# First LayerNorm's factor spread by four block-diagonal matmuls, y emptied by ScalarE, the order of work rewritten

## The chip, the cores and the metric

One core of one Trainium2 chip runs the whole kernel in one launch. The metric is the device time in microseconds. The engines are named as in the profile: PE (TensorE, matmuls), DVE (VectorE), ACT (ScalarE), POOL (GpSimd) and SP (SyncE, which here only issues transfers). Each runs its own list of instructions in order and waits on semaphores.

## What is computed

The input x is 4 x 32 x 512 x 512, fp32. Two layers follow each other. The first adds to x a 5x5 convolution of its group norm. The second, where the change lies, works on 8x8 windows:

```python
x = x + _L1_conv_ref(_gn(x), ...)          # wins: windows of 8x8 pixels, C = 32 channels
y = _layernorm(wins, pn_g, pn_b)           # over the 32 channels
a = _fastkan(y regrouped to rows of 16, k1...)   # along one window axis
d = _fastkan(y regrouped to rows of 16, k2...)   # along the other
e = _fastkan(y, k3...)                     # over the 32 channels
z = _fastkan(a + d + e, k4...)
out = z + wins

def _fastkan(x, ln_g, ln_b, ws, wb, bb):
    ln = _layernorm(x, ln_g, ln_b)
    basis = exp(-((ln[..., None] - GRID) / DENOM) ** 2)      # 8 grid points
    return basis.reshape(...) @ ws.T + silu(x) @ wb.T + bb
```

## The kernel before, in words

Phase 1 (to about 1860 us of the span) does the first layer and leaves its result and the second group norm's numbers in DRAM. Phase 2 does the second layer in 128 tiles of 16 image rows, each a tile of 128 partitions x 2048 fp32 (32 channels by 4 groups of rows). The change touches phase 2 alone.

Each of the five LayerNorms of a tile (p is the first, whose output is y; then a, d, e, z) goes through the PSUM tile `ln` (4 banks): `centre` (32 small matmuls that subtract the mean, `tiles` at L1169), a `move` by ACT to the tile `u` (L843; p has none), `deviation` (ACT squares into `sq`, L836 and L839), `variance` (PE, L1194), `root` (ACT: logarithm, then exponential, L847 and L849, giving `rstd`), `spread_out` (PE spreads `rstd` over the channels into `ln`: L1205 for p, L1209 for the others) and `apply` (DVE multiplies: L1037 for p, L1040 for the others). For p, `sum_y` (PE) then forms y in `ln`, and `evacuate_y` (DVE, L1049) takes it to the SBUF tile `y` with its bias. `ln` is used by one step at a time: `ring` on PE waits until the reader of the last step has finished.

Each of the four fastkan parts (order a, d, z, e on the engines) sums into the other PSUM tile `acc`. ACT makes two of the eight Gaussians, the anchors, with `square` (L814) and `power` (L819), and a ratio with `ratios` (L825). DVE makes the other six as a chain of products (`product`, L1081: anchor x ratio, x ratio, x ratio), in three buffers `prod`, each free again when PE has used it. PE's `basis` adds each Gaussian times its weights (L1169, 32 passes of 32x32). `base` adds silu(x) times its weights (L1250, 4 matmuls of 128x128, 8 passes), L1260 adds biases or the residual. Then DVE empties `acc`: `evacuate_a` (L1013), `transpose_out` for d (L1065), `evacuate_z` (L1008, adds a and d into z), `evacuate_out` (L1017, adds the residual). Only after that may basis 0 of the next part start (`acc_free`).

The transfers regroup data through DRAM. SP stores y and loads it as `yd0` (transposed on DVE to `yd`, L1057) and `ya`, stores a and d and loads them back as `ad_a` and `ad_d`, loads x and the residual input `fo`, and stores the result. `ya` and a's result share a buffer, so do `yd0`, d's result and `ad_d`, and z and `ad_a`. Each of SP's steps begins with `gate`, a wait that holds up everything behind it.

The order is written out by hand in one `body(t, fresh)` per engine. One body handles steps of tiles t-2 to t+2, and for most of the loop it runs as a hardware loop, one body a turn on DVE, ACT and SP, four a turn on PE. Bodies of tiles that don't exist are cut short (`live`). Before phase 2's loop DVE builds the weights in `setup` (from L943), on which PE and ACT wait (`w_ready`).

Of the kernel before, what the change touches and what calls it, by code (L numbers as in the profile page):

```python
# [12 lines left out]
P = 128  # L13
# [3 lines left out]
NB = 8  # L17
# [462 lines left out]
def phase2(nc, ctx, y0, gn2, cols, rows, ident_in, out, B, H, W, NT, TB):  # L480
# [41 lines left out]
    spread_w = sb("spread_w", 256)  # L522
    one = sb("one", 32)
# [99 lines left out]
    def _(sp):  # L623
# [153 lines left out]
        def body(t, fresh):  # L777
            if live(t - 1):
                store_a(t - 1)
            if live(t):  # L780
                load_ya(t)
            if live(t - 2):
                load_fo(t - 2)
            if live(t - 1):
                store_d(t - 1)
                load_ad_d(t - 1)
                load_ad_a(t - 1)
            if live(t - 2):
                store_result(t - 2)
            if live(t + 2):  # L790
                load_x(t + 2)
            if live(t + 1):
                store_y(t + 1)
                load_yd0(t + 1)
# [5 lines left out]
    def _(act):  # L800
# [43 lines left out]

        def root(name, t):
# [23 lines left out]
        def body(t, fresh):  # L869
            if fresh:  # L870
                before[0] = ("p", t)
            if live(t - 1):
                deviation("a", t - 1)
                root("a", t - 1)
            if live(t - 2):
                square("e", t - 2, 1)
            if live(t - 1):
                deviation("d", t - 1)
            if live(t - 2):
                power("e", t - 2, 1)  # L880
            if live(t - 1):
                square("a", t - 1, 0)
                ratios("a", t - 1)
                power("a", t - 1, 0)
                square("a", t - 1, 1)
                move("e", t - 1)
                power("a", t - 1, 1)
                root("d", t - 1)
            silus(t - 1)
            if live(t - 1):  # L890
                square("d", t - 1, 0)
                ratios("d", t - 1)
                power("d", t - 1, 0)
            if live(t - 2):
                move("z", t - 2)
                deviation("z", t - 2)
# [4 lines left out]
            if live(t - 1):  # L901
                power("d", t - 1, 1)
                deviation("e", t - 1)
                root("e", t - 1)
            if live(t - 2):
                square("z", t - 2, 0)
                ratios("z", t - 2)
                power("z", t - 2, 0)
                square("z", t - 2, 1)
                power("z", t - 2, 1)  # L910
            if live(t + 1):
                deviation("p", t + 1)
            if live(t):
                move("d", t)
            if live(t - 1):
                square("e", t - 1, 0)
            if live(t):
                move("a", t)
            if live(t - 1):
                ratios("e", t - 1)  # L920
                power("e", t - 1, 0)
            if live(t + 1):
                root("p", t + 1)
# [6 lines left out]
    def _(dve):  # L930
# [11 lines left out]
        def setup():  # L942
# [124 lines left out]
        def product(name, t, p):  # L1067

            n = seq(name, t)
            k = PRODUCTS[p]  # L1070
            slot = p % 3
            if p == 0:
                dve.wait_ge(ratio_ready, n + 1)
            if k - 1 in ANCHORS:
                src = anchor[ANCHORS.index(k - 1)]
                dve.wait_ge(anchor_ready, NA * n + ANCHORS.index(k - 1) + 1)
            else:
                src = prod[(p - 1) % 3]
                dve.wait_ge(prod_ready, NP * n + p)
            wait(dve, basis_used, NB * n + PRODUCTS[p - 3] + 1 if p >= 3 else NB * (n - 1) + PRODUCTS[p + NP - 3] + 1)  # L1080
            STT(out=prod[slot][:, :], in0=ratio[name][:, :], scalar=RATIO_MAX, in1=src[:, :], op0=ALU.min,  # L1081
                op1=ALU.mult).then_inc(prod_ready, 1)

        def body(t, fresh):
            if live(t - 2):
                product("e", t - 2, 2)
            if live(t - 1):
                apply("a", t - 1)
            if live(t - 2):
                product("e", t - 2, 3)  # L1090
                product("e", t - 2, 4)
                product("e", t - 2, 5)
            if live(t - 1):
                product("a", t - 1, 0)
                product("a", t - 1, 1)
            if live(t - 2):
                evacuate_z(t - 2)
            if live(t - 1):
                product("a", t - 1, 2)
                apply("d", t - 1)  # L1100
                product("a", t - 1, 3)
                product("a", t - 1, 4)
            if live(t):
                evacuate_y(t)
            if live(t - 1):
                product("a", t - 1, 5)
            if live(t + 1):
                normalise_x(t + 1)
            if live(t - 1):
                product("d", t - 1, 0)  # L1110
                evacuate_a(t - 1)
                product("d", t - 1, 1)
                product("d", t - 1, 2)
# [5 lines left out]
            if live(t):  # L1119
                transpose_yd(t)  # L1120
# [3 lines left out]
            if live(t - 2):  # L1124
                product("z", t - 2, 0)
            if live(t - 1):
                transpose_out(t - 1)
# [12 lines left out]
            if live(t + 1):  # L1140
                apply("p", t + 1)
# [5 lines left out]
    def _(pe):  # L1147
# [128 lines left out]
        def body(t, fresh):  # L1276
            if fresh:
                last[0] = (logged["d"], t)
            if live(t - 1):
                basis("a", t - 1, 0)  # L1280
                spread_out("d", t - 1)
                basis("a", t - 1, 1)
                basis("a", t - 1, 2)
                basis("a", t - 1, 3)
            if live(t):
                sum_y(t)
            if live(t - 1):
                basis("a", t - 1, 4)
# [3 lines left out]
            if live(t - 2):  # L1292
                centre("z", t - 2)
            if live(t - 1):
                basis("a", t - 1, 7)
            if live(t - 2):
                variance("z", t - 2)
            if live(t - 1):
                basis("d", t - 1, 0)
                basis("d", t - 1, 1)  # L1300
            if live(t - 2):
                spread_out("z", t - 2)
            if live(t - 1):
                basis("d", t - 1, 2)
                variance("e", t - 1)
                basis("d", t - 1, 3)
                basis("d", t - 1, 4)
                spread_out("e", t - 1)
                basis("d", t - 1, 5)
                basis("d", t - 1, 6)  # L1310
                others_d(t - 1)
                basis("d", t - 1, 7)
            if live(t + 1):
                centre("p", t + 1)
            if live(t):
                centre("d", t)
            if live(t - 2):
                basis("z", t - 2, 0)
                basis("z", t - 2, 1)
            if live(t):  # L1320
                centre("a", t)
            if live(t - 2):
                basis("z", t - 2, 2)
                basis("z", t - 2, 3)
            if live(t + 1):
                variance("p", t + 1)
            if live(t - 2):
                basis("z", t - 2, 4)
                basis("z", t - 2, 5)
# [6 lines left out]
            if live(t + 1):  # L1336
                spread_out("p", t + 1)
            if live(t - 1):
                basis("e", t - 1, 0)
                basis("e", t - 1, 1)  # L1340
                basis("e", t - 1, 2)
            if live(t):
                spread_out("a", t)
            if live(t - 1):
                basis("e", t - 1, 3)
            if live(t):
                centre("e", t)
            if live(t - 1):
                basis("e", t - 1, 4)
                basis("e", t - 1, 5)  # L1350
                basis("e", t - 1, 6)
                others_e(t - 1)
                basis("e", t - 1, 7)
            if live(t):
                variance("d", t)
# [111 lines left out]
```

## Time and profile before

| | us |
|---|---|
| median of 3 runs | 14348.55 |
| lowest and highest | 14331.51, 14349.67 |
| the profiled execution | 14295.39 |
| its span on the core | 14293.7 |

The page gives each engine's busy time and the span cut into slices; phase 2 fills the last 35 of its 40 slices evenly, so one period of the loop, seen in the timelines, stands for all. Of a group of instructions the profile tells the busy time, the mean length of one, the idle time of its engine just before it, and what ended that.

### The profile page before, as it was taken

The numbers are of one execution on the slowest core, as the hardware profiler recorded it, in microseconds if no ns is written. First come the engines' busy times: TensorE is split into PE (matmuls) and PEld (weight loads), VectorE is DVE, ScalarE is ACT, GpSimd is POOL, SyncE is SP. The second block draws the span as 40 slices with busy tenths as digits, with TensorE's granted clock in tenths as the row PEclk, the third lists the DMA queues.
The fourth block names the chain that finished last, engine by engine and source line by source line (L and its number), as shares of the span: only waits on it lengthen the run. The fifth ranks groups of instructions, "written<-read, shape, count | busy, mean of one in ns | idle before, by whom it ended". The sixth has DMA issues, their size and how long they took to land.

```text
span 14293.7 us, 492192 instructions
## 1 busy us (share of the span) xinstructions
PE 11794.8 (83%) x213450; PEld 4832.0 (34%) x213450; DVE 11090.8 (78%) x8285; ACT 9764.3 (68%) x6405; POOL 702.6 (5%) x1160
## 2 busy tenths in 40 slices
PE   6666658888888888888888888888888888888887
PEld 2333323333333333333333333333333333333333
DVE  3444448888888888888888888888888888888887
ACT  4555537777767777777777777767767777776776
POOL 3333300000000000000000000000000000000000
PEclk8888869999999999999999999999999999999999
DMA  6555535554454545455545454555455445454554
GB/s 161 158 161 166 159 76 109 113 119 109 107 114 113 109 107 120 111 110 109 120 111 111 108 120 109 107 114 113 108 108 115 109 106 119 111 112 106 115 112 93
DMA packets 796555, 1663.28 MB, mean 116 GB/s; under 512 B 178225, under 2 KB 178578, under 8 KB 745458
## 3 DMA queue, kind: packets, MB, share of 16 engines
q1 hardware_dynamic: 737394, 1499.36, 47.4%
q0 software_dynamic: 57344, 134.33, 2.6%
q8 instruction: 1795, 29.41, 0.9%
q14 instruction: 22, 0.18, 0.0%
HBM read 961.66 MB, written 671.10 MB: 114 GB/s over the span
## 4 chain that ended last, share of the span: by engine, by line
PE 59%; DVE 15%; issue 6%; ACT 4%; DMA 2%; SPq 1%; DVEq 0%; ACTq 0%
PE acc L1169 26%; PE acc L1250 12%; PE ln L1205 7%; DVE prod L1081 7%; PE ln L1169 5%; PE ln L1194 4%; PE ln L1209 4%; DVE uz L1040 2%; DVE z L1008 2%; DVE ua L1040 2%; PE acc L1260 2%; DMA gs<-gtab 2%; ACT sq L836 2%; DVE ya L1013 1%; ACT sq L839 1%
## 5 line engine op out<-in xcount | busy, mean ns | idle before, releaser
L1081 DVE SCALAR_TENSOR_TENSOR prod<-ratio,prod 128x2048 f32<-128x2048 f32 x2048 | 4676.4, 2283 | 131.4 <-PE acc L1169 7.6
L1081 DVE SCALAR_TENSOR_TENSOR prod<-ratio,anchor 128x2048 f32<-128x2048 f32 x1024 | 2339.1, 2284 | 99.1 <-PE acc L1169 69.9
L1169 PE MATMUL acc<-prod,cst 32*32 32x512 f32 x49152 | 2068.5, 604 | 214.1 <-DVE prod L1081 208.7
L819 ACT ACTIVATE anchor<-anchor 128x2048 f32<-128x2048 f32 x1024 | 1943.5, 1898 | 4.1
L814 ACT ACTIVATE anchor<-ua,shift 128x2048 f32<-128x2048 f32 x256 | 511.0, 1996 | 1322.4 <-DVE ua L1040 1322.4
L428 PE MATMUL pc<-X,gband 32*32 32x512 f32 x24320 | 1144.1, 686 | 290.8 <-DVE Y L353 209.1
L1194 PE MATMUL ln<-sq,s 128*32 128x256 f32 (+1 forms) x9216 | 749.8, 439 | 628.7 <-ACT sq L839 396.0
L1169 PEld LDWEIGHTS acc<-prod,cst 32*32 32x32 f32 x49152 | 851.3, 104 | 996.7 <-issue 794.5
L1205 PE MATMUL ln<-rstdp,spread_w 32*32 32x512 f32 x4096 | 1155.4, 600 | 2.7 <-ACT rstdp L849 1.6
L353 DVE SCALAR_TENSOR_TENSOR Y<-smap,nrm,pc 128x512 f32<-128x512 f32 (+1 forms) x768 | 529.1, 741 | 789.0 <-PE pc L428 789.0
L1169 PE MATMUL acc<-prod,wa 32*32 32x512 f32 x24576 | 1042.6, 627 | 51.0 <-DVE prod L1081 50.2
L1169 PE MATMUL acc<-prod,wd 32*32 32x512 f32 x24576 | 1015.7, 643 | 34.6 <-issue 34.3
L1169 PE MATMUL acc<-anchor,cst 32*32 32x512 f32 x16384 | 941.4, 675 | 18.4 <-ACT anchor L819 8.3
L1037 DVE TENSOR_TENSOR xt<-xt,ln 128x2048 f32<-128x2048 f32 x128 | 292.8, 2287 | 839.8 <-PE ln L1205 839.8
L244 ACT ACTIVATE junk<-Y 128x2048 f32<-128x2048 f32 (+1 forms) x192 | 366.9, 1911 | 816.2 <-DVE Y L353 808.5
L428 PEld LDWEIGHTS pc<-X,gband 32*32 32x32 f32 x24320 | 513.1, 111 | 812.5 <-issue 697.5
L207 POOL DMA_DIRECT2D y<-Y x1152 | 684.9, 595 | 1160.0 <-DVE Y L353 1019.8
L1194 PEld LDWEIGHTS ln<-sq,s 128*32 128x32 f32 x9216 | 270.8, 114 | 1269.3 <-issue 1158.9
L1169 PE MATMUL acc<-anchor,wa 32*32 32x512 f32 x8192 | 406.3, 632 | 276.6 <-DVE z L1008 185.2
L847 ACT ACTIVATE rstdd<-ln,eps 128x256 f32<-128x256 f32 x256 | 121.3, 474 | 692.1 <-PE ln L1194 692.1
L1169 PEld LDWEIGHTS acc<-prod,wa 32*32 32x32 f32 x24576 | 413.2, 106 | 499.7 <-issue 412.6
L1017 DVE SCALAR_TENSOR_TENSOR fo<-fo,gr,acc 128x2048 f32<-128x2048 f32 x128 | 300.4, 2347 | 362.8 <-PE acc L1169 362.8
(175 smaller groups left out, 18260.9 us busy)
## 6 DMA issues: line engine op xcount, KB each, us to landing
xt<-y SPq DMA_DIRECT2D x512, 256.0 KB, 4.2
ysc<-y SPq DMA_DIRECT2D x1024, 128.0 KB, 2.9
yd<-ysc SPq DMA_DIRECT2D x256, 512.0 KB, 4.2
ya<-ysc SPq DMA_DIRECT2D x512, 256.0 KB, 4.6
asc<-ya SPq DMA_DIRECT2D x512, 256.0 KB, 4.6
dsc<-yd SPq DMA_DIRECT2D x256, 512.0 KB, 3.7
yd<-dsc SPq DMA_DIRECT2D x1024, 128.0 KB, 4.4
z<-asc SPq DMA_DIRECT2D x1024, 128.0 KB, 7.4
```

Source lines behind the costliest of these rows:

```text
L207: pool.dma_start(dst, src).then_inc(y_stored[k], 16)
L353: nc.vector.scalar_tensor_tensor(out=Y[k % NY][0:np_, u, :], in0=smap[0:np_, 2 * r + q % 2, :], scalar=nrm[k % 2][0:np_, 0:1], in1=pc[(FIR ...
L428: ins = nc.tensor.matmul(pc[(first_bank + q) % 6][32 * j:32 * j + 32, :], wt[32 * q:32 * q + 32, dx, :], src[32 * q:32 * q + 32, slot, dx: ...
L814: A(anchor[i][:, :], u[name][:, :], ACT.Square, bias=shift[:, 4 * IDX[name] + i:4 * IDX[name] + i + 1]).then_inc(exponent_ready, 1)
L819: A(anchor[i][:, :], anchor[i][:, :], ACT.Exp, scale=-1.0).then_inc(anchor_ready, 1)
L1040: STT(out=u[name][:, :], in0=u[name][:, :], scalar=gain[:, IDX[name]:IDX[name] + 1], in1=flat(), op0=ALU.mult, op1=ALU.mult).then_inc(u_re ...
L1081: STT(out=prod[slot][:, :], in0=ratio[name][:, :], scalar=RATIO_MAX, in1=src[:, :], op0=ALU.min, op1=ALU.mult).then_inc(prod_ready, 1)
L1169: ins = MM(dst[32 * j:32 * j + 32, q, :], weights[32 * q:32 * q + 32, :], src[32 * q:32 * q + 32, 512 * j:512 * j + 512], start=start, sto ...
L1194: ins = MM(ln[g:g + 32, 0, 0:n], MEANS[name][:, 32 * h:32 * h + 32], sq[:, 512 * a + n * h:512 * a + n * h + n], start=(h == 0), stop=(h = ...
L1205: ins = MM(ln[g:g + 32, b, :], spread_w[g:g + 32, 32 * b:32 * b + 32], rstd[name][g:g + 32, :], start=True, stop=True, skip_group_check=True)
L1209: ins = MM(ln[:, a, 256 * h:256 * h + 256], spread_w[g:g + 32, P * h:P * h + P], rstd[name][g:g + 32, :], start=True, stop=True, skip_grou ...
L1250: ins = MM(acc[:, j, :], square_w[name][:, :], sil[name][:, 512 * j:512 * j + 512], start=False, stop=False, skip_group_check=True)
```

## The change

- `spread_out("p")`: instead of four 32x32 matmuls for each group of 32 partitions (16 in all), four matmuls with 128x128 weights, one for each of the four banks of `ln`. Their weights, `spread_p`, are block-diagonal and are built in `setup` from `spread_w` with a memset and 16 small copies.
- y is emptied by ACT (`ACT.Identity` with the bias) instead of DVE. It no longer waits for `s_ready["e"]`, since ACT itself made that silu earlier in its list. ACT also gets a function `evacuate_a`, which no body calls; a stays with DVE.
- `product` waits by another formula for its buffer, which gives the same numbers.
- The bodies of all five lists are reordered, mostly so that e's last bases and products, and the spread of p, come early in the next body, before `basis("a", 0)`. The steps of a tile stay the same. The matmuls of the base parts stay, as do the transfers, but SP's order is another.

```diff
+    spread_p = sb("spread_p", 4 * P)
...
         def body(t, fresh):
+            if live(t):
+                store_y(t)
             if live(t - 1):
                 store_a(t - 1)
             if live(t):
+                load_yd0(t)
                 load_ya(t)
             if live(t - 2):
                 load_fo(t - 2)
...
-            if live(t - 2):
-                store_result(t - 2)
             if live(t + 2):
                 load_x(t + 2)
-            if live(t + 1):
-                store_y(t + 1)
-                load_yd0(t + 1)
+            if live(t - 2):
+                store_result(t - 2)
...
+        def evacuate_y(t):
+            act.wait_ge(y_summed, t + 1)
+            if not known(t) or t >= 1:
+                act.wait_ge(centred["e"], t)
+                act.wait_ge(y_stored, 128 * t)
+            A(y[:, :], flat(), ACT.Identity, bias=part("bp")).then_inc(y_ready, 1)
...
+            step(nc.vector.memset(spread_p[:, :], 0.0))
...
+            for a in range(4):
+                for q in range(4):
+                    g = slice(32 * q, 32 * q + 32)
+                    step(nc.vector.tensor_copy(spread_p[g, P * a + 32 * q:P * a + 32 * q + 32], spread_w[g, 32 * a:32 * a + 32]))
...
-            wait(dve, basis_used, NB * n + PRODUCTS[p - 3] + 1 if p >= 3 else NB * (n - 1) + PRODUCTS[p + NP - 3] + 1)
+            wait(dve, basis_used, NB * n + PRODUCTS[p - 3] + 1 if p >= 3 else NB * (n - 1) + PRODUCTS[range(p, NP, 3)[-1]] + 1)
...
                 if name == "p":
-                    for b in range(4):
-                        ins = MM(ln[g:g + 32, b, :], spread_w[g:g + 32, 32 * b:32 * b + 32], rstd[name][g:g + 32, :], start=True, stop=True,
-                                 skip_group_check=True)
+                    ins = MM(ln[:, a, :], spread_p[:, P * a:P * a + P], rstd[name][:, :], start=True, stop=True, skip_group_check=True)
```

The new lists of one body in the middle of the loop (T is t; numbers are those of product and basis, with tiles t-1 for a, d, e and t-2 for z unless said):

```
DVE  product a1, apply d, evacuate_z(T-2), product a2, apply p(T), product a3 a4 a5 d0 d1, evacuate_a, product d2,
     apply z, product d3 d4, normalise_x(T+1), product d5, apply e, product z0, transpose_yd(T), transpose_out,
     product z1 z2 z3 z4, residual_weights, product z5 e0 e1, evacuate_out(T-2), apply a(T), product e2 e3 e4 e5, a0(T)
PE   variance d, basis e6(T-2), others_e(T-2), spread d, basis e7(T-2), spread p(T), basis a0 a1 a2, centre z,
     basis a3 a4, sum_y(T), basis a5 a6, others_a, basis a7, variance z, spread z, basis d0 d1 d2, variance e,
     basis d3, spread e, basis d4 d5 d6, others_d, centre p(T+1), basis d7, variance p(T+1), basis z0 z1 z2,
     centre d(T), basis z3 z4 z5, centre a(T), basis z6, others_z, variance a(T), basis z7, spread a(T),
     basis e0 e1, centre e(T), basis e2 e3 e4 e5
ACT  evacuate_y(T), square d1, root z, deviation e, power d1, root e, square z0, ratios z, power z0, square z1,
     deviation p(T+1), power z1, root p(T+1), square e0, move d(T), ratios e, power e0, move a(T), deviation a(T),
     square e1, root a(T), deviation d(T), power e1, square a0(T), move e(T), ratios a(T), power a0(T),
     square a1(T), root d(T), power a1(T), silus of a, e, d (T) and z (T-1), square d0(T), move z(T-1),
     ratios d(T), power d0(T), deviation z(T-1)
SP   store_y(T), store_a, load_yd0(T), load_ya(T), load_fo(T-2), store_d, load_ad_d, load_ad_a, load_x(T+2),
     store_result(T-2)
```

## Rows read from the trace of the kernel before

**Rows 1.** The page, part 1: busy us, share of the span, instructions

```profile
PE 11794.8 (83%) x213450; PEld 4832.0 (34%) x213450; DVE 11090.8 (78%) x8285; ACT 9764.3 (68%) x6405; POOL 702.6 (5%) x1160
```

**Rows 2.** One line of the kernel, L1017: duration min/median/max, first and last start

```profile
L1017 DVE SCALAR_TENSOR_TENSOR fo<-fo,gr,acc x128: 2346/2347/2349, 2169.1 to 14284.1; 128x2048 f32<-128x2048 f32 x128
```

**Rows 3.** Stretches: length, busy us (instructions), granted clock, DMA share, GB/s

```profile
2264.50:14093.30 11828.80, 10175.15 (x180731) 4122.07 (x180729) 9957.46 (x5058) 8467.93 (x5553) 0.00 (x0) 0.95 0.50 111
...
7924.80:8023.90 99.10, 83.72 (x1468) 33.66 (x1464) 80.69 (x41) 68.45 (x45) 0.00 (x0) 0.95 0.49 108
...
8119.40:8214.50 95.10, 82.12 (x1468) 33.49 (x1464) 80.66 (x41) 68.80 (x45) 0.00 (x0) 0.95 0.51 112
```

**Rows 4.** Groups on DVE, four periods (7829.2 to 8214.5): busy, mean ns, idle before

```profile
L1017 DVE SCALAR_TENSOR_TENSOR fo<-fo,gr,acc 128x2048 f32<-128x2048 f32 x4 | 9.4, 2347 | 11.4 <-PE acc L1169 11.4
...
L1037 DVE TENSOR_TENSOR xt<-xt,ln 128x2048 f32<-128x2048 f32 x4 | 9.1, 2286 | 24.5 <-PE ln L1205 24.5
L1003 DVE TENSOR_SCALAR xt<-xt,gs 128x2048 f32<-128x2048 f32 x4 | 5.4, 1346 | 4.7 <-DMA gs<-gtab 4.7
```

**Rows 5.** Groups on PE in the same four periods

```profile
L1205 PE MATMUL ln<-rstdp,spread_w 32*32 32x512 f32 x128 | 35.3, 589 | 0.0
...
L1250 PE MATMUL acc<-sila,square_wa 128*128 128x512 f32 x32 | 14.8, 605 | 0.0
```

**Rows 6.** Timeline of PE: start, length, instruction, count [idle before, releaser]

```profile
8027.83 1.78 PE L1169 MATMUL acc<-anchor,wa 32*32 32x512 f32 x32 [3.06 <-issue]
...
8038.85 1.15 PE L1169 MATMUL acc<-prod,wa 32*32 32x512 f32 x32 [0.68 <-DVE prod L1081]
...
8048.92 1.93 PE L1194 MATMUL ln<-sq,s 128*32 128x256 f32 x16 [3.01 <-ACT sq L839]
...
8057.62 1.07 PE L1194 MATMUL ln<-sq,s 128*32 128x256 f32 x16 [1.63 <-DVE uz L1040]
...
8091.79 7.54 PE L1205 MATMUL ln<-rstdp,spread_w 32*32 32x512 f32 x29
...
8122.13 1.15 PE L1169 MATMUL acc<-anchor,wa 32*32 32x512 f32 x32 [1.90 <-DVE z L1008]
```

**Rows 7.** Timeline of DVE, same period

```profile
8034.01 2.28 DVE L1081 SCALAR_TENSOR_TENSOR prod<-ratio,anchor 128x2048 f32<-128x2048 f32 x1
8036.42 2.29 DVE L1081 SCALAR_TENSOR_TENSOR prod<-ratio,prod 128x2048 f32<-128x2048 f32 x1
8038.63 2.34 DVE L1049 TENSOR_SCALAR y<-ln,cst 128x2048 f32<-128x2048 f32 x1
```

**Rows 8.** Timeline of ACT, same period

```profile
8019.37 1.86 ACT L843 ACTIVATE ue<-ln 128x2048 f32<-128x2048 f32 x1
...
8025.78 1.28 ACT L853 ACT_TABLE_LOAD   x1
...
8035.70 2.01 ACT L814 ACTIVATE anchor<-ud,shift 128x2048 f32<-128x2048 f32 x1
```

**Rows 9.** Timeline of SP's queue, same period: start and length of the issue

```profile
8036.56 2.95 SPq L691 DMA_DIRECT2D xt<-y  x4
...
8041.35 4.50 SPq L713 DMA_DIRECT2D ysc<-y  x8
8048.62 0.89 SPq L726 DMA_DIRECT2D yd<-ysc  x2
8050.21 3.33 SPq L733 DMA_DIRECT2D asc<-ya  x4
...
8094.65 4.67 SPq L775 DMA_DIRECT2D result<-fo  x8
```

**Rows 10.** Transfers of that period: KB each, median us from issue to landing

```profile
yd<-ysc SPq DMA_DIRECT2D x2, 512.0 KB, 4.3
...
z<-asc SPq DMA_DIRECT2D x8, 128.0 KB, 8.0
```

**Rows 11.** Timeline of DVE in the setup of phase 2

```profile
1905.59 0.78 DVE L996 COPY square_wa<-wa 32x32 f32<-32x32 f32 x4
```

More of the change, by code:

```diff
@@ L843, in move, with evacuate_a @@
             A(u[name][:, :], flat(), ACT.Copy).then_inc(moved[name], 1)
+        def evacuate_y(t):
[4 more added lines that the diff above has]
+            A(y[:, :], flat(), ACT.Identity, bias=part("bp")).then_inc(y_ready, 1)
+        def evacuate_a(t):
+            act.wait_ge(basis_used, used("a", t))
+            A(ao[:, :], acc[:, :, :].rearrange("p a w -> p (a w)"), ACT.Identity, bias=part("ca")).then_inc(ao_ready, 1)
         def root(name, t):
@@ L870, in body @@
             if fresh:
[L871 to L874, printed above, removed]
-            if live(t - 2):
[L876 to L896, printed above, removed]
+                before[0] = ("z", t - 2)
+            if live(t):
+                evacuate_y(t)
             if live(t - 1):
@@ L915, in body @@
             if live(t - 1):
-                square("e", t - 1, 0)
+                ratios("e", t - 1)
+                power("e", t - 1, 0)
             if live(t):
                 move("a", t)
+                deviation("a", t)
             if live(t - 1):
[L920 to L923, printed above, removed]
+                square("e", t - 1, 1)
+            if live(t):
+                root("a", t)
+                deviation("d", t)
+            if live(t - 1):
+                power("e", t - 1, 1)
+            if live(t):
+                square("a", t, 0)
+                move("e", t)
+                ratios("a", t)
+                power("a", t, 0)
+                square("a", t, 1)
+                root("d", t)
+                power("a", t, 1)
+            silus(t)
+            if live(t):
+                square("d", t, 0)
+            if live(t - 1):
+                move("z", t - 1)
+            if live(t):
+                ratios("d", t)
+                power("d", t, 0)
+            if live(t - 1):
+                deviation("z", t - 1)
         act.wait_ge(w_ready, 1)
@@ L1139, in body @@
                 evacuate_out(t - 2)
-            if live(t + 1):
-                apply("p", t + 1)
+            if live(t):
+                apply("a", t)
+            if live(t - 1):
+                product("e", t - 1, 2)
+                product("e", t - 1, 3)
+                product("e", t - 1, 4)
+                product("e", t - 1, 5)
+            if live(t):
+                product("a", t, 0)
         setup()
@@ L1277, in body @@
             if fresh:
[L1278 removed]
+                last[0] = (moved["e"], t)
+            if live(t - 1):
+                variance("d", t - 1)
+            if live(t - 2):
+                basis("e", t - 2, 6)
+                others_e(t - 2)
+            if live(t - 1):
+                spread_out("d", t - 1)
+            if live(t - 2):
+                basis("e", t - 2, 7)
+            if live(t):
+                spread_out("p", t)
             if live(t - 1):
                 basis("a", t - 1, 0)
[L1281 removed]
                 basis("a", t - 1, 1)
                 basis("a", t - 1, 2)
+            if live(t - 2):
+                centre("z", t - 2)
+            if live(t - 1):
                 basis("a", t - 1, 3)
+                basis("a", t - 1, 4)
             if live(t):
@@ L1311, in body @@
                 others_d(t - 1)
+            if live(t + 1):
+                centre("p", t + 1)
+            if live(t - 1):
                 basis("d", t - 1, 7)
             if live(t + 1):
-                centre("p", t + 1)
+                variance("p", t + 1)
+            if live(t - 2):
+                basis("z", t - 2, 0)
+                basis("z", t - 2, 1)
+                basis("z", t - 2, 2)
             if live(t):
@@ L1348, in body @@
             if live(t - 1):
+                basis("e", t - 1, 2)
+                basis("e", t - 1, 3)
                 basis("e", t - 1, 4)
                 basis("e", t - 1, 5)
[L1351 to L1355, printed above, removed]
         def unrolled():
```

71 lines of the change are left out of this document (24 added, 47 removed).

## The prediction, made before the changed kernel was run

> **What bounds the kernel now.** I read four views. First the page's busy times: no engine is busy for more than 83% of the span [rows 1], so what sets the time is how work is handed from engine to engine. Second, the repetition: the residual is added once a tile, 128 times between 2169.1 and 14284.1 us [rows 2], so a period is (14284.1 - 2169.1) / 127 = 95.4 us and the loop is some 12.1 ms of the span. The stretch of 124 periods [rows 3] gives for one period: PE 82.1, DVE 80.3, ACT 68.3 us busy. DVE, the busiest in real work (PE's busy time includes half-rate matmuls, below), is idle 15.1 us a period. Third, where DVE waits in four periods [rows 4]: 24.5 / 4 = 6.1 us before the multiplication by the first LayerNorm's spread factor (L1037), 11.4 / 4 = 2.9 us before the residual (L1017), 4.7 / 4 = 1.2 us for x; the rest is at ud, uz, z and the outward transposes. Fourth, PE's timeline at those places: the sixteen small matmuls of L1205 run for 8.8 us (35.3 / 4) [rows 5], start after start, right before DVE's longest wait [rows 6], and ACT then stands still until `ua` is multiplied. PE also waits itself, 1.9 to 3.1 us at a time, and after such waits its matmuls are seen at half rate: the variance sum takes 1.93 us after an idle of 3.01 and 1.07 us otherwise [rows 6]. The granted clock is 0.95 in the stretch, that is 2.4 GHz with short falls to 1.2; a period with a longer fall costs 99.1 instead of 95.1 us [rows 3]. So the bound is a ring: DVE waits for PE, then ACT for DVE, then PE for both.
>
> **The spread of the first factor.** Removed: 16 matmuls of 32x32 weights (32 passes), busy 35.3 / 4 = 8.8 us [rows 5], which is also what DVE sees of them. Added: 4 matmuls with 128x128 weights and 512 columns, the very shape of the base part at L1250, whose 8 passes are busy 14.8 / 4 = 3.7 us [rows 5]. DVE gets the factor 8.8 - 3.7 = 5.1 us sooner. PE itself saves less, because the end of the old spread ran beside the next basis, at most one basis of 1.15 us [rows 6]: between 4.0 and 5.1, and I take 4.7. The weights are mostly zeros, which no row says is cheaper or dearer. Starts 0.23 us apart (7.54 us less one matmul, over 28 steps) show the old ones running one behind another, though they use four separate squares of the array.
> The Trainium skill (TensorE: Matmul & The Clock Gate, Part 3) has matmuls in different row groups run together, 3.07 times as fast for four. By that rule the old form would have cost 8.8 / 3.07 = 2.9 us and the new one would lose 0.8 us a period; the row of before decides against it, since four matmuls in a row go to the same square.
>
> **y emptied by ScalarE.** DVE loses L1049, 2.34 us busy, of which 0.07 overlap the next start (a product of 2.28 starts its successor after 2.21) [rows 7]: 2.27. ACT gets one 128x2048 pass out of PSUM: not shown with a bias; between 1.86 (the same copy without bias) and 2.01 us (a square with a bias) [rows 8]. I take 1.9; ACT goes from 68.3 to 70.2 us. The other bound is two table loads of 1.28 us around it [rows 8], 4.5 us in all.
> The Trainium skill (ScalarE: Activation LUTs, Table sets) has identity in every table set, so it would ask for no load; no row of before shows Identity here.
>
> **The new order, walked.** DVE's floor is 80.3 - 2.3 = 78.0 us busy. A product that reads the one before it starts 2.41 us after it instead of 2.21, that is 0.12 after its end [rows 7]; ten such gaps a period are 1.2. Floor: 79.2. For the stalls that remain I walked one period of the new lists by hand with these durations: product 2.21/2.41, apply and emptying 2.26, basis or centring 1.12 and base 3.63 (1.15 and 3.7 less the overlap with what follows), variance 1.08 and the small spreads, also 16 matmuls of 256 columns, the same, spread of the first factor 3.63, ACT pass 1.8 to 1.9 [rows 5 to 8], handover 0.15 to 0.3. Time 0 is the second product of a.
> - PE has basis 6 and the base part of e, and the addition of d, done at 1.3, spreads d by 2.3, uses product 7 of e by 3.5 and spreads the first factor by 7.1. DVE: second product of a to 2.2, waits 0.3, apply d, empty z, third product, apply p at 9.3. Its 6.1 us wait is gone, because two instructions now stand where it stood idle and the spread is 5.1 us shorter.
> - Basis a0 to a2 run 7.4 to 10.8. Centring z waits for apply p (11.6), ends at 12.9; ACT moves uz by 15.0, makes d's ratio and first anchor by 18.8; the first product of d could start at 18.4 and waits 0.5. y is summed by 16.4, emptied by ACT 20.3 to 22.3. Basis a7 ends at 23.4; emptying a waits 0.2.
> - d: spread z 25.8 to 26.9, bases d0 to d2, variance and spread of e by 34.3, base d by 42.3, basis d7 44.5; the outward transposes start at 45.3 and wait for nothing.
> - z: z0 starts at 48.0 after the transposes, base z ends at 63.0, basis z7 at 65.2. DVE is free at 64.0 and waits 1.3 for the residual (before: 2.9). Apply a, products of e, first of a, and the next round begins at about 81.5 with PE and ACT where they stood at time 0.
> Stalls: 0.3 + 0.5 + 0.2 + 1.3 = 2.3. In one period of four PE's loop turns, seen as an idle of 3.06 instead of 1.90 us [rows 6]: 1.2 / 4 = 0.3 more; and 0.4 for uneven handovers. **Period: 79.2 + 2.3 + 0.3 + 0.4 = 82.2 us.** PE has then 82.1 - 4.7 = 77.4 busy, less the half-rate part (2 or 3 us), about 75; its longest idle in the walk is 1.5 us, half of that after which rows 6 show half rate, so I expect a clock near 1.0.
>
> **SP's queue.** Storing y now stands before storing a, loading yd0 behind it, and the result's store is the last, behind the x load, whose gate is the next tile's y sum. So after the y sum (16.2) SP issues x for 3.3 us, the result 4.7, y 4.5 [rows 9] (to 28.7; y has been ready since 22.3), a 3.3 (to 32.0), then yd0 for 0.9. It lands 4.3 us later in before; a longer landing, 8.0 us, is shown behind other transfers [rows 10]. So yd0 is there between 37.2 and 41, and DVE asks for it at 43.0: covered, by 2 to 6 us. x lands at 24 and is asked for at 34.6, so its wait of 1.2 goes; ya has over 10 us to spare. The same bytes in 82 us take the transfers' share from 0.50 to 0.58. If this cover fails, each us late is a us of the period, because DVE's whole list stands behind the transpose.
>
> **Setup** adds a memset and 16 copies of 32x32 on DVE before the weights are declared ready: 4 copies take 0.78 us [rows 11], so 3.3 us, once. The partial bodies at both ends are given no gain. Unused functions cost nothing.
>
> **Sum.** The profiled execution took 14295.4 us (span 14293.7); the median shown is 14348.55, 0.37% more. 127 x (95.4 - 82.2) = 1676; 14295.4 - 1676 + 3 = 12622 us, times 1.0037 is **12670 us**.
>
> **Rivals.**
> 1. Handovers stay rough and half-rate stretches remain. For it: before, a fall costs 4 us (99.1 against 95.1) and PE still has some eight waits a period. Against it: none is over 1.5 us in my walk. Period 82.2 + 4.3 = 86.5; 14295.4 - 127 x 8.9 + 3 = 13168, x 1.0037 = 13220 us.
> 2. The y path is late by SP's order: store, a's store and load take 3 us more than the walk's late bound, DVE stands 3 us. Period 85.2: 14295.4 - 127 x 10.2 + 3 = 13003, so 13050 us. For it: the result's megabyte now goes ahead of y's. Against it: transfers keep pace with their issue in rows 9.
> 3. ACT reloads tables around Identity: 2.6 us in the path y, root z, spread z, bases of d, apply z. Some 1.5 to 2.6 of it shows; period 84.5, 12960 us.
> 4. Slower than before: the same path as in 2, where DVE's in-order list stalls on the yd transpose. It decides from 13.2 us of stall, that is yd0 landing after 43 + 13.2 = 56, at least 15 us behind the late bound. For that all transfers from the result's store to the yd load, 13.4 us of issue in rows 9, would have to take twice as long. At 15 us of stall the period is 97.2: 14295.4 + 127 x 1.8 + 3 = 14527, so 14580 us.
> 5. Nothing moves: the ring is closed elsewhere, say by ACT's chain from apply a to the anchors, and the DVE idle only changes place. Period 95.4, 14350 us. Against it: ACT's longest idle ends by `ua`, which the walk reaches earlier.
>
> **Chances.** Forecast and its neighbourhood (12360 to 12950) 0.60; rival 1 0.20; rivals 2 and 3 together 0.13; rival 4 0.04; rival 5 0.03. The low end is DVE's floor with 0.6 us of stalls: 79.8, 14295.4 - 127 x 15.6 + 3 = 12317, so 12360 us. The high end is rival 1, 13220. Under 0.2% (about what a measurement tells from no change, 29 us) is left for two thirds of rival 5, the rest of it being a small gain. Faster 0.94, same 0.02, slower 0.04.
>
> **What would show it.** The period between residual additions at 82 us, DVE's busy share near 95%; the spread at 3.7 us, no wait before L1037; a wait of 1 to 2 us before the residual; no DVE wait ended by the yd load or by gs; Identity passes of 1.9 us and two table loads a period; clock 0.98 or more. It is wrong if PE's idle gaps stay at 3 us, if ACT ends the waits for ratios and anchors by more than 1 us each, or if the yd transpose waits for a DMA.

## The result, and the profile after

The changed kernel takes 12976.95 us (median; 12949.24 to 12997.69), the kernel before beside it 14343.54: a ratio of 0.9047, 95% interval 0.9029 to 0.9065. That is 9.5% faster; forecast were 12670 us and a range of 12360 to 13220. The profiled execution has a span of 12947.6 us.

The engines over the span, then the loop's stretch (length, busy us of PE, PEld, DVE, ACT, POOL, granted clock, DMA share, GB/s), then the line of the residual (compare [rows 1 to 3]):

```profile
PE 10943.2 (85%) x210378; PEld 4906.4 (38%) x210378; DVE 10814.8 (84%) x8174; ACT 9991.6 (77%) x6534; POOL 701.7 (5%) x1160
...
2213.00:12768.00 10555.00, 9382.60 (x177948) 4203.30 (x177928) 9699.02 (x4940) 8698.05 (x5685) 0.00 (x0) 0.97 0.56 125
...
L1038 DVE SCALAR_TENSOR_TENSOR fo<-fo,gr,acc x128: 2346/2348/2350, 2127.9 to 12938.0; 128x2048 f32<-128x2048 f32 x128
```

A period is (12938.0 - 2127.9) / 127 = 85.1 us, against 95.4 before and 82.2 forecast. The stretch holds 124 of them: for one, PE is busy 75.7, DVE 78.2, ACT 70.1 us. The gain is 10.3 us a period, 1305 us; the other 41 us of the span's 1346 lie before the first residual, which starts at 2127.9 instead of 2169.1 us.

Where DVE, ACT and PE wait, from 2298.1 to 12596.2 (121 periods), in the form of [rows 4, 5]:

```profile
L1102 DVE SCALAR_TENSOR_TENSOR prod<-ratio,prod 128x2048 f32<-128x2048 f32 x1927 | 4407.4, 2287 | 220.6 <-PE acc L1187 74.6
L1102 DVE SCALAR_TENSOR_TENSOR prod<-ratio,anchor 128x2048 f32<-128x2048 f32 x964 | 2204.3, 2287 | 125.7 <-ACT anchor L820 75.5 <-PE acc L1187 50.0
...
L1078 DVE STREAM_TRANSPOSE yd<-yd 128x1024 f32<-128x1024 f32 x240 | 284.1, 1222 | 43.0 <-DMA yd<-ysc 42.5
L1061 DVE SCALAR_TENSOR_TENSOR ud<-ud,gain,ln 128x2048 f32<-128x2048 f32 x121 | 284.1, 2348 | 167.6 <-PE ln L1225 164.5
...
L1038 DVE SCALAR_TENSOR_TENSOR fo<-fo,gr,acc 128x2048 f32<-128x2048 f32 x120 | 281.7, 2348 | 270.1 <-PE acc L1187 270.1
...
L1058 DVE TENSOR_TENSOR xt<-xt,ln 128x2048 f32<-128x2048 f32 x121 | 276.0, 2281 | 0.0
L1024 DVE TENSOR_SCALAR xt<-xt,gs 128x2048 f32<-128x2048 f32 x120 | 160.9, 1341 | 0.0
...
L851 ACT ACTIVATE y<-ln,cst 128x2048 f32<-128x2048 f32 x121 | 236.0, 1950 | 0.0
...
L1222 PE MATMUL ln<-rstdp,spread_p 128*128 128x512 f32 x968 | 444.3, 602 | 200.0 <-DVE ud L1061 200.0
```

The two waits that led the list before, for the spread (6.1 us a period) and for x (1.2), are gone. Left are 270.1 / 120 = 2.25 us before the residual, 167.6 / 121 = 1.39 before apply d, 1.04 before the products from an anchor, 1.82 before the other products, of which 1.2 are the gaps of dependent products, and 0.36 for yd0. The spread takes 444.3 / 121 = 3.7 us.

The periods are not alike. By the starts of L1038, every fourth is 89.1 us on average and the others 84.3. Nearly all the difference lies at two places on DVE: in the long periods it waits 3.6 us before apply d and 3.7 us before products, in the others 0.6 and 1.0 us. The residual waits 1.6 us in the long ones and 2.4 in the others. The timelines of a long period (PE, then DVE):

```profile
6999.33 1.68 PE L1212 MATMUL ln<-sq,s 128*32 128x256 f32 x16 [4.09 <-issue]
```

```profile
7003.13 2.29 DVE L1102 SCALAR_TENSOR_TENSOR prod<-ratio,prod 128x2048 f32<-128x2048 f32 x1 [3.77 <-PE acc L1187]
7008.92 2.35 DVE L1061 SCALAR_TENSOR_TENSOR ud<-ud,gain,ln 128x2048 f32<-128x2048 f32 x1 [3.50 <-PE ln L1225]
```

PE stands 4.09 us before variance d, the first matmul of its four-body loop, with nothing to wait for ("issue"; over the 29 turns of the stretch the mean is 3.6 us); DVE then waits 3.77 and 3.50 us. In the next period DVE's same two instructions wait 0 and 1.40. The turn of PE's loop is no longer beside a wait.

PE at three other places near there:

```profile
6986.07 2.02 PE L1187 MATMUL acc<-anchor,cst 32*32 32x512 f32 x32 [1.62 <-DVE fo L1038]
...
7011.66 3.67 PE L1222 MATMUL ln<-rstdp,spread_p 128*128 128x512 f32 x8 [1.73 <-DVE ud L1061]
...
7056.23 2.02 PE L1187 MATMUL acc<-anchor,cst 32*32 32x512 f32 x32 [2.98 <-DVE yd L1086]
```

The spread has to wait for apply d, since both use `ln`; and before z0 PE stands for 2.98 us, after which the basis takes 2.02 instead of 1.15 us: the half rate of [rows 6] is still there (granted clock 0.97, not 1.0). It follows shorter idles too: the first line shows e0 at 2.02 us after 1.62 us of idle, and of the 20 starts of z0 between 4000 and 5700 us 14 took 1.97 to 2.02 us, after idles of 0.83 to 3.12 us, and five took 1.15, after idles of 0.86 to 1.97. The last idle alone doesn't decide it.

### The profile page after: what moved, and what is told of

Read it like the earlier page. It is cut to its first block, busy times and chain, and to the rows that moved or that the text cites. A ratio compares the mean times of both kernels' runs of the same rounds, so it can differ in the third digit from the quotient of the medians.

```text
span 12947.6 us, 485603 instructions
## 1 busy us (share of the span) xinstructions
PE 10943.2 (85%) x210378; PEld 4906.4 (38%) x210378; DVE 10814.8 (84%) x8174; ACT 9991.6 (77%) x6534; POOL 701.7 (5%) x1160
## 4 chain that ended last, share of the span: by engine, by line
PE 56%; DVE 12%; issue 9%; SPq 4%; DMA 2%; ACT 2%; DVEq 0%; ACTq 0%
PE acc L1187 29%; PE acc L1266 11%; PE ln L1187 6%; PE ln L1222 4%; PE ln L1212 3%; DVE prod L1102 2%; DVE ud L1061 2%; DVE fo L1038 2%; PE ln L1225 2%; DMA yd<-ysc 2%; DVE yd L1086 2%; DVE uz L1061 2%; DVE yd L1078 2%; PE acc L1276 1%; ACT anchor L820 1%
## 5 line engine op out<-in xcount | busy, mean ns | idle before, releaser
L1187 PE MATMUL acc<-prod,cst 32*32 32x512 f32 x49152 | 2386.5, 645 | 34.9 <-issue 27.5
L1187 PEld LDWEIGHTS acc<-prod,cst 32*32 32x32 f32 x49152 | 897.5, 107 | 845.9 <-issue 666.9
L1187 PE MATMUL acc<-anchor,cst 32*32 32x512 f32 x16384 | 817.6, 675 | 448.0 <-DVE yd L1086 218.6
L1187 PE MATMUL acc<-prod,wa 32*32 32x512 f32 x24576 | 1008.5, 599 | 0.0
L1212 PE MATMUL ln<-sq,s 128*32 128x256 f32 (+1 forms) x9216 | 708.9, 419 | 353.9 <-ACT sq L837 149.8
L815 ACT ACTIVATE anchor<-ue,shift 128x2048 f32<-128x2048 f32 x256 | 510.9, 1996 | 255.4 <-PE acc L1187 252.6
L1222 PE MATMUL ln<-rstdp,spread_p 128*128 128x512 f32 x1024 | 474.7, 607 | 211.3 <-DVE ud L1061 209.8
L1187 PEld LDWEIGHTS acc<-prod,wa 32*32 32x32 f32 x24576 | 451.5, 103 | 387.7 <-issue 277.6
L837 ACT ACTIVATE sq<-ln 128x2048 f32<-128x2048 f32 x128 | 240.4, 1878 | 439.1 <-PE ln L1187 439.1
L1187 PEld LDWEIGHTS acc<-prod,wd 32*32 32x32 f32 x24576 | 427.8, 103 | 393.0 <-issue 300.8
L1038 DVE SCALAR_TENSOR_TENSOR fo<-fo,gr,acc 128x2048 f32<-128x2048 f32 x128 | 300.5, 2348 | 282.8 <-PE acc L1187 282.8
```

Of the source, the lines that this page charges most:

```text
L815: A(anchor[i][:, :], u[name][:, :], ACT.Square, bias=shift[:, 4 * IDX[name] + i:4 * IDX[name] + i + 1]).then_inc(exponent_ready, 1)
L1038: STT(out=fo[:, :], in0=fo[:, :], scalar=gr[:, 2:3], in1=acc[:, :, :].rearrange("p a w -> p (a w)"), op0=ALU.mult, op1=ALU.add).then_inc(o ...
L1187: ins = MM(dst[32 * j:32 * j + 32, q, :], weights[32 * q:32 * q + 32, :], src[32 * q:32 * q + 32, 512 * j:512 * j + 512], start=start, sto ...
L1212: ins = MM(ln[g:g + 32, 0, 0:n], MEANS[name][:, 32 * h:32 * h + 32], sq[:, 512 * a + n * h:512 * a + n * h + n], start=(h == 0), stop=(h = ...
L1222: ins = MM(ln[:, a, :], spread_p[:, P * a:P * a + P], rstd[name][:, :], start=True, stop=True, skip_group_check=True)
```

## Experiments

Ratios are to the kernel before, each with runs of that kernel on the same chip; differences are taken between ratios and turned into us by its 14340. Over 127 periods, 0.001 is 14.3 us, or 0.11 us a period. The intervals are about 0.002 to each side, so a difference of two ratios is known to some 0.0025, or 36 us.

**1. PE's list turned.** The five steps from `variance("d")` to `basis("e", 7)` go from the head of the body to its end, with t one higher.

```diff
-                last[0] = (moved["e"], t)
-            if live(t - 1):
-                variance("d", t - 1)
-            if live(t - 2):
-                basis("e", t - 2, 6)
-                others_e(t - 2)
...
+                last[0] = (u_ready["d"], t)
             if live(t):
                 spread_out("p", t)
```

> The changed kernel with PE's list turned: its body ends with variance d, basis e6, others_e, spread d, basis e7 and begins with spread p, where PE waits about 1.6 us for DVE's apply d in every period. Every fourth period of the changed kernel is 88 to 91 us instead of 83 to 85, and PE stands 4.1 us before variance d there. Theory A (the turn of PE's four-body loop, which stood before basis a0 and so beside an existing wait in the kernel of before, now stands where PE would not have waited): some 1.6 us of the 4.1 find cover, the long periods shrink by 1.5 to 3 us, 30 turns, so 45 to 90 us less than the changed kernel. Rival B (the long periods come from something else that recurs, such as the transfers): same time as the changed kernel, long periods stay at 88 to 91.

12969.02 us, ratio 0.9045 [0.9028, 0.9063]: no difference. Among the waits in its stretch (total, times, longest):

```profile
PE ln L1222 <- issue: 111.7, 29, 4.2
...
DVE xt L1058 <- PE ln L1222: 107.9, 29, 4.8
```

The 29 turns now cost 3.9 us each before the spread, where an ordinary period waits 1.6. So part is beside the old wait, but apply p, which waited for nothing, is late 3.7 us in each of these periods. Theory A had forecast 45 to 90 us less, and rival B no change, which is what came. The time alone thus speaks for B; the next run tells the two apart.

**2. Two bodies a turn.** `UNROLL = 2`.

> The changed kernel with two bodies a turn on PE instead of four: 61 turns instead of 30. Theory A: every second period is long by 4.8 us, 30 more of them, so 140 to 150 us more than the changed kernel. Rival B: the beat of four periods stays and the time moves by less than 30 us.

13052.47 us, ratio 0.9111 [0.9096, 0.9127]: 0.0064 or 92 us more, 3.0 us for each of the 31 added turns (61 instead of 30). Theory A had forecast 140 to 150 us, rival B under 30. Now long and short periods alternate (84.3, 87.7, 84.1, 88.9, 83.1, 88.7; the means are 87.8 and 85.0). The beat follows the turns: rival B is out, and Theory A was right in the cause and too high in the price.

**3. The result's store ahead of the x load.**

```diff
+            if live(t - 2):
+                store_result(t - 2)
             if live(t + 2):
                 load_x(t + 2)
-            if live(t - 2):
-                store_result(t - 2)
```

> The changed kernel with one swap on SP: store_result(t-2) ahead of load_x(t+2), as it was before the change, so that between the sum of y and y's store only the x load is issued. Theory C (the order on SP makes the yd0 load late): the waits of DVE for yd0, 43 us over 121 periods and about 1 us where they occur, go, and PE's wait before basis z0 (1.7 us a period, behind the transposes) shrinks: 40 to 130 us less than the changed kernel. Rival D (it only changes places with the next wait, for the residual): within 30 us of the changed kernel.

12941.78 us, ratio 0.9034 [0.9018, 0.9049], 0.0013 or 19 us below the changed kernel, within both intervals. DVE's waits for yd0 are gone from the list (no row), and PE's before z0 fell from 209.0 to 126.7 us in the same stretch (2213 to 12768 us), but the residual still waits 267.2 us (273.6 before), and DVE now waits 61.8 us for d's last basis before the outward transposes (3.9 before). Rival D: the wait was real, 0.36 us a period, and almost nothing hung on it.

**4. The old spread in the new order.**

```diff
-                    ins = MM(ln[:, a, :], spread_p[:, P * a:P * a + P], rstd[name][:, :], start=True, stop=True, skip_group_check=True)
+                    for b in range(4):
+                        ins = MM(ln[g:g + 32, b, :], spread_w[g:g + 32, 32 * b:32 * b + 32], rstd[name][g:g + 32, :], start=True, stop=True,
+                                 skip_group_check=True)
```

> The changed kernel with the old sixteen 32x32 matmuls for the first factor's spread, all else as changed. PE has 8.8 instead of 3.7 us there, with basis a0 behind it. Theory E (that place is on the path of the period): 4 to 5.1 us a period, 500 to 650 us more than the changed kernel, so about 13500 to 13600. Rival F (DVE near its floor covers part of it): 100 to 350 us more. The two together tell how much of the gain of 1370 us is the four matmuls' and how much the order's.

14642.07 us, ratio 1.0223 [1.0204, 1.0242]: slower than the kernel before. The spread is worth 0.1176 or 1686 us here, 13.3 us a period, more than twice what both theories allowed. Its PE timeline, and the stretch of that spread (columns as above):

```profile
7016.76 13.48 PE L1223 MATMUL ln<-rstdp,spread_w 32*32 32x512 f32 x29 [1.81 <-DVE ud L1061]
```

```profile
7016.80:7032.80 16.00, 16.00 (x63) 3.79 (x64) 3.93 (x2) 3.19 (x2) 0.00 (x0) 0.54 0.00 0
```

And the same sixteen matmuls in the kernel before:

```profile
8091.80:8100.60 8.80, 8.80 (x79) 2.76 (x64) 2.35 (x1) 5.58 (x4) 0.00 (x0) 1.00 0.72 137
```

In the new order they run at a granted clock of 0.54, nearly all at 1.2 GHz, and take 16.0 us, though PE has no idle in them; until basis a0 joins the last three, only one 32x32 square is at work. In the old order they run at 2.4 GHz. The 12.3 us between 16.0 and the 3.7 us of the four matmuls are nearly all of the 13.3.

**5. The new spread in the old order.** The kernel before, with the four matmuls of the diff and their setup only.

> The kernel of before with only the four block-diagonal matmuls (and their setup). In the old order the sixteen small matmuls took 8.8 us at a granted clock of 1.00, while in the changed order they took 16 us at 0.54 (the run with the old spread). Theory G (what the spread saves depends on the clock it meets, and here it is 8.8 - 3.7): DVE's wait before the multiplication shrinks from 6.1 to about 1 us, up to 5.1 us a period, 400 to 650 us less than before, 13700 to 13930. Rival H (the spread is worth 13 us a period wherever it stands, as in the run of the changed order): 1600 us less, 12700. The rest to the changed kernel, 700 to 950 us by G, is then the order's and y's.

13652.17 us, ratio 0.9545 [0.9527, 0.9564]: 0.0455, 652 us, 5.1 us a period, and DVE's wait before the multiplication is 133.3 / 116 = 1.1 us instead of 6.1. That is Theory G, 8.8 - 3.7. The rest of the change (order and y) then gives 0.0498, 714 us, 5.6 us a period.

**6. y by DVE in the new order.** ACT's `evacuate_y(t)` out, DVE's in between `product("a", t - 1, 4)` and `product("a", t - 1, 5)`.

> The changed kernel with y emptied by DVE as before, between the second and third product after a's anchor, and not by ACT. DVE gets 2.27 us a period. By my sum (DVE near its floor) that is 2.27 us less what of DVE's remaining 7 us of idle takes it up: 100 to 290 us more. Rival (the stalls on DVE are set by PE's list, and the place of y's emptying is before one of them, the wait of 0.5 us for the first product of d): 0 to 100 us more.

13236.5 us, ratio 0.9249 [0.9223, 0.9274]: 0.0202, 290 us, 2.28 us a period. The upper end of the first expectation, and out of the rival's reach: DVE's 7 us of idle took up none of its 2.27 us.

**7. The small matmuls, issued across squares.**

```diff
+                    for b in range(4):
+                        h = 32 * b
+                        ins = MM(ln[h:h + 32, a, :], spread_w[h:h + 32, g:g + 32], rstd[name][h:h + 32, :], start=True, stop=True,
+                                 skip_group_check=True)
```

> The changed kernel with the old sixteen 32x32 matmuls, but issued so that four in a row go to four different squares of the array, each with its own rows of partitions, and not four to the same square. Theory I (they ran one behind another only because of the order of issue; the basis matmuls, 32 passes over sixteen squares, take 1.15 us): 8 rounds of four passes of 0.23 us, some 1.9 to 2.5 us for the spread, against 3.7 with the block-diagonal ones: 0 to 230 us less than the changed kernel. The Trainium skill (TensorE: Matmul & The Clock Gate, Part 3) says that matmuls in different row groups run together. Rival J (small weights and few active squares are slow and halve the granted clock whatever the order): near the run with the old spread, 14642.

12952.2 us, ratio 0.9055 [0.9039, 0.9072], the same as the changed kernel. The group in four periods:

```profile
L1224 PE MATMUL ln<-rstdp,spread_w 32*32 32x512 f32 x128 | 14.5, 589 | 6.7 <-DVE ud L1061 6.7
```

14.5 / 4 = 3.6 us against 8.8 for the same sixteen matmuls in the other order of issue, 2.4 times as fast; not the 1.9 to 2.5 us expected. In this order of the kernel, the order of issue was the whole fault of the old spread. (Four in a row now also go to one bank of `ln` and not to four; the run doesn't separate the two.) Rival J is out. By the Trainium skill (TensorE: Matmul & The Clock Gate, Part 3) four row groups give 3.07 times. Here it is 2.4, and the measurement decides.

**8. Eight bodies a turn.** `UNROLL = 8`.

> The changed kernel with eight bodies a turn on PE instead of four, 15 turns instead of 30. Two bodies a turn cost 75 us more for 30 more turns (2.5 us a turn). Theory A: 15 turns less, 35 to 40 us less than the changed kernel, and only every eighth period is a long one. Rival: longer code makes each turn longer or adds waits for instructions, no gain.

12901.14 us, ratio 0.9016 [0.8999, 0.9034]: 0.0031, 45 us less for 15 turns fewer, again 3.0 us a turn. Taken alone this is hardly more than the uncertainty, but from run 2 to here 46 turns go and 0.0095 or 136 us, 3.0 us each, clear of it. One period in eight is now long, 88.0 us on average; at the other seven places in the turn the means are 84.6 to 85.9. A long period is thus 3.0 us longer than the mean of the others here, 2.8 in run 2 and 4.8 in the changed kernel, whose other periods are the shorter ones (84.3).

**9. z started earlier.** With the swap of run 3:

```diff
                 others_d(t - 1)
+                basis("d", t - 1, 7)
             if live(t + 1):
                 centre("p", t + 1)
-            if live(t - 1):
-                basis("d", t - 1, 7)
+            if live(t - 2):
+                basis("z", t - 2, 0)
             if live(t + 1):
                 variance("p", t + 1)
...
-            if live(t - 2):
-                product("z", t - 2, 0)
             if live(t):
                 transpose_yd(t)
             if live(t - 1):
                 transpose_out(t - 1)
             if live(t - 2):
+                product("z", t - 2, 0)
                 product("z", t - 2, 1)
```

> The changed kernel with result_first's swap on SP and z's start moved forward: PE uses d's last product before it centres p, and z's basis 0 stands before variance p; DVE does both transposes before the first product of z. In the changed kernel PE stands 1.2 us before variance p and 2.7 to 3.0 us before z0, then runs z0 to z3 at half rate, and DVE later stands 1.8 us and more before the residual (2.2 us a period). Theory K (the walk missed the half rate behind those two idles that lie close together, and this is why the residual waits 2.2 and not 1.3 us): z0 starts some 3 us earlier after idles of 2 us at most, at full rate, the wait before the residual goes under 1 us, 130 to 250 us less than result_first alone (12940). Rival L (the period is set by DVE's list and by the turn and not by acc between d and z): within 50 us of 12940.

13119.58 us, ratio 0.9163 [0.9147, 0.9178]: 0.0129 or 185 us slower than run 3. Its waits in the same stretch:

```profile
DVE fo L1038 <- PE acc L1186: 369.1, 121, 7.6
PE acc L1186 <- DVE yd L1086: 242.7, 121, 2.9
...
DVE yd L1086 <- PE acc L1186: 160.6, 118, 7.4
```

z0 did start after a single wait of 2.0 us and at full rate in the period looked at, and every fourth period is only 82.1 to 83.6 us. The others are 83 to 96. DVE now waits for d's last basis (1.3 us a period) and still for the residual (3.1). Both Theory K (130 to 250 us less) and rival L (within 50 us) missed. Since several steps were moved on PE and DVE, which of them did the harm is open.

**10. Spread d between the halves of e's others**, with the swap on SP, the turn of run 1 and `UNROLL = 8`.

```diff
                 basis("e", t - 1, 6)
-                others_e(t - 1)
+                base("e", t - 1)
             if live(t):
                 spread_out("d", t)
             if live(t - 1):
+                add_d(t - 1)
                 basis("e", t - 1, 7)
```

> The changed kernel with the swap on SP, eight bodies a turn, the turn before spread p, and spread d put between the two halves of e's others (after the base part, before the 32 matmuls that add d), so that DVE's apply d can start 1.1 us earlier. If the wait before apply d (1.4 us a period, most of it in the long periods) and the turn are what they seem, and their gains add: 35 for the swap, 75 for the turns, up to 100 for the split: 12770 to 12850. If DVE's next wait takes it up: 12870 to 12900.

12791.91 us, ratio 0.8932 [0.8917, 0.8947]: 1.3% faster than the changed kernel, the fastest of all. Its waits:

```profile
DVE fo L1038 <- PE acc L1187: 299.5, 125, 7.8
...
PE ln L1222 <- DVE ud L1061: 82.3, 110, 1.4
...
DVE ud L1061 <- PE ln L1225: 27.0, 52, 1.1
```

In the stretch from 2213 to 12768 us, the wait before apply d fell from 166.6 to 27.0 us and PE's wait before the spread from 204.5 to 82.3, while the residual's rose from 273.6 to 299.5. Less the 0.0031 of run 8 and the 0.0013 of run 3, 0.0071 or 102 us are left for the split together with the turned list: by sum the 100 expected, though the split was not run alone and the sum carries the uncertainty of all three differences.

**11. Runs 9 and 10 together.**

> Both of the two runs before together. If they act on different waits the gains add: 12550 to 12720, periods near 82. DVE's floor of 79.2 us a period would be 12300. If they overlap, no better than the better of the two.

12917.12 us, ratio 0.9019 [0.9004, 0.9034]: 0.0087 or 125 us slower than run 10. The gains neither added (12550 to 12720) nor left the better of the two: most of the 185 us that run 9 lost is lost here too.

## Why the prediction came out as it did

The direction, the mechanism and the range held; the likeliest value was 307 us low. For the loop alone the miss is larger, 127 x (85.1 - 82.2) = 368 us: the start of phase 2, for which no gain was forecast, gave 41 us the other way. The terms:

- **DVE's floor** was forecast at 78.0 busy plus 1.2 of gaps; 78.2 busy were measured. ACT 70.2 forecast, 70.1 measured; PE 75 and 75.7.
- **y** was costed at 2.27 us of DVE and nothing of ACT. Run 6 gives 2.28; Identity takes 1.95 us, within 1.86 to 2.01, and there are two table loads a period as before: rival 3 is out. The Trainium skill (ScalarE: Activation LUTs, Table sets) has identity in every table set, and the trace agrees: 121 of each of the two loads in 121 periods.
- **The spread**: 5.1 us sooner for DVE, 3.7 us long. Both hold (run 5 and the profile after), in the old order. That its price depends on the order was not seen: in the new one the old matmuls would have cost 16 and not 8.8 us. For the total it makes no difference, as the sum started from the kernel before, but a reader who takes the parts one by one gets another split: the order and y alone, run 4, give a kernel 2.2% slower.
- **The walk's stalls** were 2.3, plus 0.3 for the turn and 0.4 for the rest, 3.0 in all; measured are 5.7 (85.1 less 78.2 busy less 1.2). This is the step that failed, in four terms. (a) The turn: 0.3 forecast, 3.0 / 4 = 0.75 by runs 2 and 8. I took the excess of [rows 6], 3.06 over 1.90, for its whole cost; it was what stuck out of a wait. (b) Apply d and the chain behind it: 0.3 forecast, 1.39 measured, two thirds of it in the long periods, so partly the same loss as (a). The walk let the spread of p follow spread d at once, but the `ring` makes it wait for apply d (1.73 us on PE), and a's bases start later by that. (c) The residual: 1.3 forecast, 2.25 measured, behind half-rate matmuls. The walk ran all at 2.4 GHz ("a clock near 1.0"), since its longest idle was 1.5 us and [rows 6] show half rate after 3.01. The trace after shows it after 1.62 us as well: the granted clock is 0.97, and 3% of 85.1 is 2.6 us a period of lost rate, some of it beside waits. What share of (c) it makes up isn't settled: run 9 meant to show it and changed more than that, and there the residual waited 3.1 us though z0 ran at full rate in the periods looked at. (d) The products: 0.5 forecast, for the first of d alone; measured are (74.6 + 50.0) / 121 = 1.03 us of waits for PE to free a buffer and 75.5 / 121 = 0.62 for ACT's anchors, more than half of it in the long periods. With yd0's 0.36 these waits of DVE make up the 5.7; the turn's 0.75 is within them.
- **The yd path** (rival 2): forecast covered by 2 to 6 us. It was not, by 0.36 us a period, 1.33 and 0.84 in the two periods looked at. Three of the issues took longer than in [rows 9]:

```profile
7023.72 2.07 SPq L692 DMA_DIRECT2D xt<-y  x4
...
7026.52 5.34 SPq L776 DMA_DIRECT2D result<-fo  x8
7032.69 5.12 SPq L714 DMA_DIRECT2D ysc<-y  x8
7038.10 2.88 SPq L734 DMA_DIRECT2D asc<-ya  x4
7041.24 1.76 SPq L727 DMA_DIRECT2D yd<-ysc  x2
```

  5.34, 5.12 and 1.76 us instead of 4.67, 4.50 and 0.89 (x's and a's were shorter). The issue of the yd0 load starts 17.5 us after that of x, forecast were 15.8. DVE has the data 9.7 us after that start, at 7050.91; forecast were 5.2 to 8.9. From issue to landing the load's median is 5.7 us over the 121 periods, against 4.3 in [rows 10]. Run 3 shows that the lateness cost hardly anything, since the next wait took its place. That corrects the prediction's "each us late is a us of the period".
- **The rivals**: in number, rival 2 (85.2 us) and rival 3 (84.5) lie nearest to the measured 85.1. That is chance, since run 3 and the table loads rule out their mechanisms. In mechanism rival 1 (86.5 us) was the nearest. Its two grounds were both there: falls of the clock, and waits; what it lacked was the turn. The measured 12976.95 us also lies just outside the neighbourhood of the forecast (12360 to 12950), to which 0.60 had been given.
- Of what would have shown the forecast wrong, PE's gap of 2.98 us and the yd wait for a DMA are in the trace. Of the signs for it, the period (85.1, not 82), DVE's busy share (92% of the stretch, not near 95%), the residual's wait (2.25, not 1 to 2) and the clock (0.97, not 0.98) fell short. No wait before L1058, no wait for gs, Identity at 1.9 us and the spread at 3.7 us were right.
- **A reading and a sum** of the prediction were off and changed no term: [rows 6] show a basis at full rate (1.15 us) after an idle of 1.90, so its matmuls don't run at half rate after every such wait, and the old spread's starts are (7.54 - 0.59) / 28 = 0.25 us apart, not 0.23.

## What to carry to other kernels

A walk of the new lists with durations from the trace gets the bound and the gain in kind right, if each buffer's ring is walked too and PE's loop turn is priced as it stands alone and not by what it adds to a wait. Issue small matmuls so that neighbours go to different squares of the array: in the new order that alone gave what the block-diagonal weights gave (run 7; it was not run in the old order). And run the parts of a change in both orders: a reordering can be a loss before another part and a gain after it.

## What the runs showed of the hardware

- Sixteen 32x32 matmuls on a diagonal, four in a row to one square, take 8.8 us at 2.4 GHz; issued round the four squares (and with the banks in another order) 3.6 us, with 128x128 block-diagonal weights 3.7 us.
- With only one square at work and no idle, the clock was granted at 0.54 over 16 us in one order of the kernel and at 1.00 over 8.8 us in another. Ahead of the slow ones PE had been idle for 1.81 us; ahead of the fast ones there was no idle. What decides it was not tried.
- A turn of PE's hardware loop, with some 1450 matmuls a body, costs about 3.0 us of time, whether two, four or eight bodies make a turn (136 us for 46 turns, runs 2 and 8); at a place without other waits PE is seen idle for 3.1 to 3.6 us on average. The trace doesn't say what takes this time.
